# Context of an attention layer from the keys times x, with the folded value and output weights applied behind, instead of from values made first

## The chip, the cores and the metric

The kernel runs on one core of one Trainium2 chip. The metric is the device time of one execution in microseconds (us), the median of several runs. The engines are called PE (TensorE, matrix products), DVE (VectorE), ACT (ScalarE), POOL (GpSimd) and SP (SyncE, which here only issues transfers). All data are float32.

## The reference, cut to what matters

The input is x, 32 pictures of 16 x 16 pixels with 32 channels. Four pairs of layers follow, each with a normalisation over the channels and a residual addition. The change is in the first layer alone, a linear attention with 4 heads of 32 channels. In the notation of the kernel, for one picture, with `xn` the normalised x of 256 tokens x 32 channels:

```
k = softmax over the tokens of (xn @ w_k)         # 256 x 128
q = softmax over the channels of a head of (xn @ w_q)
v = xn @ w_v / 256                                # 256 x 128
context[h] = k[h].T @ v[h]                        # 32 x 32 for each head
y = q @ (context, head by head) / sqrt(32) @ w_out + b_out
```

The rest of the layers (a spectral filter layer, a triangle product, two scans, two recurrences and a mixture of experts) comes behind and is not touched. The preparation of the spectral filters, however, is interleaved with the attention and shares its engines.

## The kernel before

The 32 pictures lie as 8 groups of 4: a partition is one channel of one of four pictures (q = 0 to 3), and a row of 2048 elements holds 8 groups x 256 tokens. The attention works on chunks of 512 columns (2 groups); there are 4 chunks (j), and for each chunk 4 units (u = 4 j + q), one for each q, so 16 units. A unit is two pictures.

The value weights and the output weights are folded once into `wvo`, per q a 128 x 128 block in which only the rows of q are not zero. The softmax of the keys is divided out late, in v_ctx.

Every engine has its own instruction queue, written in the order of the code, and waits on named semaphores. All four loops run over turns i = 0, 1, 2, ... and in a turn treat several units, each at another step:

- PE in turn i: the key projection of unit i (`attn_proj`, bank 0), the transposes of the exponentials of unit i-1 (`attn_mid`, L768, bank 3), the query projection of unit i (bank 2) and the values of unit i (bank 1), both in `attn_q_v`, the context of unit i-2 (`attn_ctx`, L780, bank 6), and once for every four units the output product of a whole chunk (`attn_out`, turns 6, 10, 14, 18).
- DVE in turn i: v_k (L1612, the maximum of the keys of unit i), v_qw of unit i-1 (L1630 to L1635), v_q (L1619 to L1625, ends with the signal `q_shift`), v_ctx of unit i-2 (L1640 to L1645).
- ACT in turn i: a_q of unit i-1 (L1294), a_kn of unit i-1 (L1300, copies the transposed keys to SBUF), a_k (L1279, the exponential), filter work, a_v (L1288, copies the values out of bank 1), a_y when a chunk is done (L1304).
- POOL: q_normalise (L582) and the spreading of the filters (L590).

The filters (`filters(m)`, 16 of them, banks 4 and 5) are put into the turns 5 to 15: two in each of the turns 5 to 9 (one behind the query product, here called A, one behind the context, here called B), one, an A, in each of the turns 10 to 15. Filter A and B use the same banks: the next starts on PE when ACT has copied the last one out (`a_filters`, L1308, L1312, L1313).

PE matmuls are recorded in the trace at L666 when they go through the helper `full`; for float32 each appears as two records. The names tell them apart: `wvo,xn` are the values, `xn,sb_w_attn` the projections, `arena` 64*32 the filters.

Of the kernel before, what the change touches and what calls it, by code (L numbers as in the profile page):

```python
# [107 lines left out]
def build(nc, force_steps=False, **d):  # L108
    x, out = d["x"], d["out"]
    with ExitStack() as ctx:  # L110
# [273 lines left out]

        kE = buf(BANK)
        kN = buf(BANK)
        vo = buf(BANK)
        qb = buf(BANK)
        qe = buf(BANK)
        qn = buf(BANK, QN)  # L390
# [271 lines left out]
        def _(pe):  # L662
# [80 lines left out]
                    pe.wait_ge(S("ln_logged"), 3)  # L743
                    pe.wait_ge(S("wvo"), 1)

            def attn_q_v(u):
                j, q = divmod(u, NQ)
                if u >= 1:
                    pe.wait_ge(S("q_shift"), u)
                full(bank[:, 2, :], wq[:, q, :], flat(xn, j)).then_inc(S("q_ps"), 1)  # L750
                for m in filter_turn(u, 0):
                    filters(m)
                if u >= 1:
                    pe.wait_ge(S("v_sb"), u)
                for i in range(4):
                    last = full(bank[:, 1, i * P:(i + 1) * P], xn[:, j * BANK + i * P:j * BANK + (i + 1) * P],
                                wvo[:, q, :])
                last.then_inc(S("v_ps"), 1)

            def attn_mid(u):  # L760
                pe.wait_ge(S("k_exp"), u + 1)
# [6 lines left out]
                    last = pe.transpose(bank[:, 3, i * P:(i + 1) * P], kE[:, u % 2, i * P:(i + 1) * P], ident)  # L768
                last.then_inc(S("k_tr"), 1)

            def attn_ctx(u):
                pe.wait_ge(S("k_rows"), u + 1)
                pe.wait_ge(S("v_sb"), u + 1)
                if u >= 1:
                    pe.wait_ge(S("ctx_sb"), u)
                for g in range(2):
                    for half in range(2):
                        for h in range(HEADS):
                            cols = slice((2 * g + half) * P + C * h, (2 * g + half) * P + C * h + C)
                            last = mm(bank[C * h:C * h + C, 6, g * C:(g + 1) * C], kN[:, u % 2, cols], vo[:, u % 2, cols],  # L780
                                      start=(half == 0), stop=(half == 1))
                last.then_inc(S("ctx_ps"), 1)

            def attn_out(j):
# [13 lines left out]
                ln_centre(pe, CH + j, flat(yb, j))  # L798

            for i in range(U + 3):  # L800
                if i < U:
                    attn_proj(i)
                if i == FILT_FROM - 2:
                    filter_lags()
                if 0 <= i - 1 < U:
                    attn_mid(i - 1)
                if i == FILT_FROM - 1:
                    filter_spectra()
                if i < U:
                    attn_q_v(i)  # L810
                if 0 <= i - 2 < U:
                    attn_ctx(i - 2)
                if i == U:
                    pe.wait_ge(S("filt_sb"), C // 2)
                    keep_busy(BUSY_DRAIN, 4)
                if i >= 3 and (i - 3) % NQ == NQ - 1:
                    attn_out((i - 3) // NQ)
                for m in filter_turn(i, 1):
                    filters(m)
                if i == U:  # L820
                    centre_y(0)
                if i == U + 1:
                    pe.wait_ge(S("filt_sb"), C // 2)
                    centre_y(1)
                    ln_spread(pe, CH)
# [409 lines left out]
        def _(act):  # L1235
# [45 lines left out]
                                          accum_out=kz[:, 2 * u + g:2 * u + g + 1])  # L1281
                last.then_inc(S("k_exp"), 1)

            def a_v(u):
                act.wait_ge(S("v_ps"), u + 1)
                if u >= 2:
                    act.wait_ge(S("ctx_ps"), u - 1)
                act.activation(vo[:, u % 2, :], bank[:, 1, :], ACT.Copy).then_inc(S("v_sb"), 1)  # L1288

            def a_q(u):  # L1290
                act.wait_ge(S("q_shift"), u + 1)
                if u >= 2:
# [3 lines left out]
            def a_kn(u):  # L1296
                act.wait_ge(S("k_tr"), u + 1)
                if u >= 2:
                    act.wait_ge(S("ctx_ps"), u - 1)
                act.activation(kN[:, u % 2, :], bank[:, 3, :], ACT.Copy).then_inc(S("k_rows"), 1)  # L1300

            def a_y(j):
# [13 lines left out]
            for i in range(U + 3):  # L1316
# [13 lines left out]
                    a_filters(m)  # L1330
                if i == 0:
                    ln_rstd(act, 3)
                if i < U:
                    a_v(i)
                if i == 1:
                    filter_setup()
                if i in (SCALE_FROM, SCALE_FROM + 1):
# [224 lines left out]
        def _(dve):  # L1562
# [64 lines left out]
            def v_qw(u):  # L1627
# [5 lines left out]
                if u >= QN:  # L1633
# [2 lines left out]
                              qrz[:, u % 2, :].rearrange("p (k o) -> p k o", o=1).to_broadcast([P, 16, 32]))\  # L1636
                    .then_inc(S("q_weight"), 1)

            def v_ctx(u):
                link(dve.reciprocal(rkz[:, 2 * u:2 * u + 2], kz[:, 2 * u:2 * u + 2]))  # L1640
                dve.wait_ge(S("ctx_ps"), u + 1)
                if u >= 2 * NQ:
                    dve.wait_ge(S("attn_ps"), u // NQ - 1)
                rz = rkz[:, 2 * u:2 * u + 2].rearrange("p (g o) -> p g o", o=1).to_broadcast([P, 2, C])
                dve.tensor_tensor(cwt[:, u % (2 * NQ), :, :], bank[:, 6, 0:2 * C].rearrange("p (g c) -> p g c", g=2), rz,  # L1645
                                  ALU.mult).then_inc(S("ctx_sb"), 1)

            for i in range(U + 2):
                if i < U:
                    v_k(i)  # L1650
                if i == 0:
                    apply_x(1)
                    apply_x(2)
                if 0 <= i - 1 < U:
                    v_qw(i - 1)
                if i < U:
                    v_q(i)
                if i == 0:
                    apply_x(3)
                if 0 <= i - 2 < U:  # L1660
                    v_ctx(i - 2)
# [455 lines left out]
```

## Time and profile before

| what | us |
|---|---|
| median of 3 runs | 355.37 |
| lowest and highest | 354.14, 356.04 |
| the profiled execution's own time | 356.39 |
| its span in the trace | 354.6 |

The profiled execution is one single execution. Its own time is 1.8 us longer than its span, which runs from the first to the last instruction of the trace. The attention stretch is the part of the span from 14 to about 104 us. Changes worked out from the trace are differences of starts.

### The profile page before, as it was taken

What the parts mean: (1) busy time and instruction counts of PE and PEld (TensorE: products, weight loads), DVE (VectorE), ACT (ScalarE), POOL (GpSimd) and SP (SyncE); (2) the same over time, 40 slices, a digit from 0 to 9 for tenths busy, and PEclk for the clock granted to TensorE, in tenths of its full rate; (3) what the DMA queues carried; (4) which work ended last, traced back from release to release, by engine and by line L of the source; (5) the groups of instructions that cost most, each with busy time, mean ns of one, the idle gap of its engine ahead of it and who ended that gap; (6) DMA issues with size and microseconds to landing.
All of it is one profiled execution on the core that took longest, in us unless ns stands there. A gap on an engine that the chain in (4) does not pass through costs nothing.

```text
span 354.6 us, 9939 instructions
## 1 busy us (share of the span) xinstructions
PE 321.2 (91%) x4254; PEld 220.6 (62%) x4254; DVE 213.9 (60%) x458; ACT 191.2 (54%) x417; POOL 72.9 (21%) x79
## 2 busy tenths in 40 slices
PE   6978999999999899989887999979999989998990
PEld 2445665656655788956655537957756757763980
DVE  5689957879974732134876766343437353444993
ACT  2898779898868530014395355654345425323650
POOL 4027688877660000100000000000003000000100
PEclk9999999999999999969999999999999999999996
DMA  7970000000007000003000000000000000000004
GB/s 219 151 213 4 2 2 2 4 4 2 5 22 157 2 4 4 4 3 62 2 0 2 2 0 3 0 5 2 2 0 2 0 2 2 3 2 1 2 0 121
DMA packets 7572, 8.99 MB, mean 25 GB/s; under 512 B 3856, under 2 KB 6816, under 8 KB 7200
## 3 DMA queue, kind: packets, MB, share of 16 engines
q1 hardware_dynamic: 5862, 7.28, 9.5%
q10 hardware_dynamic: 1664, 1.05, 1.0%
q8 instruction: 35, 0.57, 0.7%
q14 instruction: 11, 0.09, 0.1%
HBM read 5.70 MB, written 1.05 MB: 19 GB/s over the span
## 4 chain that ended last, share of the span: by engine, by line
PE 68%; DVE 12%; ACT 9%; issue 4%; DMA 4%; SPq 2%; DVEq 0%; ACTq 0%
PE bank L666 28%; PE bank L1125 6%; PE bank L286 6%; PE bank L1039 4%; PE bank L1050 4%; PE bank L280 4%; DMA arena<-in_w_spec 4%; PE bank L867 2%; PE bank L891 2%; PE bank L303 2%; SPq L530 2%; PE bank L1016 1%; PE bank L780 1%; PE bank L768 1%; PE bank L965 1%
## 5 line engine op out<-in xcount | busy, mean ns | idle before, releaser
L343 ACT ACTIVATE sq<-bank 128x512 f32<-128x512 f32 x33 | 19.5, 591 | 41.1 <-PE bank L280 30.4
L349 ACT ACTIVATE lnv<-bank 128x512 f32<-128x512 f32 x33 | 19.7, 596 | 39.3 <-PE bank L286 39.2
L666 PE MATMUL bank<-xn,sb_w_attn 128*128 128x512 f32 x64 | 34.5, 621 | 3.2 <-DVE attn_scratch L1625 1.8
L286 PE MATMUL bank<-sq,sb_consts 128*128 128x512 f32 x66 | 34.2, 608 | 0.4 <-ACT sq L343 0.4
L590 POOL COPY arena<-arena 64x512 f32<-64x512 f32 (+1 forms) x32 | 33.0, 1105 | 5.4 <-ACT arena L1313 4.6
L1125 PEld LDWEIGHTS bank<-arena,sb_w_late 128*128 128x128 f32 x180 | 23.5, 191 | 10.2 <-DVE arena L1923 6.7
L666 PE MATMUL bank<-arena 64*32 64x256 f32 (+4 forms) x450 | 25.6, 389 | 2.2 <-ACT arena L1313 1.3
L582 POOL TENSOR_TENSOR attn_scratch<-attn_scratch 128x512 f32<-128x512 f32 x16 | 20.4, 1272 | 33.2 <-DVE attn_scratch L1635 33.2
L1050 PE MATMUL bank<-arena,sb_w_late 128*128 128x128 f32 x136 | 26.4, 277 | 0.0
L1039 PE MATMUL bank<-arena,sb_consts 128*128 128x128 f32 x136 | 26.1, 276 | 0.0
L1125 PE MATMUL bank<-arena,sb_w_late 128*128 128x128 f32 (+1 forms) x180 | 25.8, 280 | 0.2 <-DVE arena L334 0.2
L1455 ACT ACTIVATE arena<-bank 128x128 f32<-128x128 f32 x68 | 18.9, 277 | 12.6 <-PE bank L1050 12.5
L1923 DVE SCALAR_TENSOR_TENSOR arena<-bank,xn 128x128 f32<-128x128 f32 x30 | 8.8, 292 | 26.3 <-PE bank L1125 25.6
L666 PEld LDWEIGHTS bank<-arena 64*32 64x32 f32 (+3 forms) x450 | 16.3, 170 | 13.2 <-issue 6.1
L280 PE MATMUL bank<-xQ,sb_consts 128*128 128x512 f32 x36 | 20.4, 661 | 1.6 <-DMA sb_consts<-in_consts 1.4
L1039 PEld LDWEIGHTS bank<-arena,sb_consts 128*128 128x128 f32 x136 | 20.5, 192 | 1.4 <-issue 1.4
L354 ACT ACTIVATE rs<-lnv 128x512 f32<-128x512 f32 x33 | 20.8, 630 | 1.0
L1050 PEld LDWEIGHTS bank<-arena,sb_w_late 128*128 128x128 f32 x136 | 20.6, 192 | 0.2
L666 PE MATMUL bank<-sb_consts 128*128 128x512 f32 (+1 forms) x46 | 19.9, 546 | 0.0
L666 PE MATMUL bank<-arena,attn_scratch 128*32 128x128 f32 (+2 forms) x768 | 17.4, 246 | 2.7 <-issue 2.0
L666 PEld LDWEIGHTS bank<-wvo,xn 128*128 128x128 f32 x128 | 15.9, 191 | 6.1 <-issue 6.1
L666 PEld LDWEIGHTS bank<-arena,attn_scratch 128*32 128x32 f32 (+1 forms) x768 | 15.9, 135 | 4.4 <-issue 3.2
(220 smaller groups left out, 633.7 us busy)
## 6 DMA issues: line engine op xcount, KB each, us to landing
sb_w_late<-in_w_late SPq DMA_DIRECT2D x1, 1100.5 KB, 17.4
arena<-in_w_spec SPq DMA_DIRECT2D x4, 256.0 KB
arena<-arena SPq DMA_DIRECT2D x4, 256.0 KB, 4.2
arena<-fourier SPq DMA_DIRECT2D x1, 768.0 KB, 15.3
sb_w_attn<-in_w_attn SPq DMA_DIRECT2D x1, 641.0 KB, 7.6
xR<-in_x ACTq DMA_DIRECT2D x4, 128.0 KB, 3.2
xR<-in_x SPq DMA_DIRECT2D x4, 128.0 KB, 3.9
arena<-arena SPq DMA_DIRECT2D x4, 128.0 KB, 2.5
```

Of the source, the lines that this page charges most:

```text
L280: pe.matmul(bank[:, centre_bank(i), :], centre, src, start=True, stop=True).then_inc(S("ln_centred"), 1)
L286: pe.matmul(bank[:, var_bank(i), :], mean32, sq[:, i % 2, :], start=True, stop=True)\
L343: act.activation(sq[:, i % 2, :], bank[:, centre_bank(i), :], ACT.Square).then_inc(S("ln_squared"), 1)
L349: act.activation(lnv[:, i % 2, :], bank[:, var_bank(i), :], ACT.Ln, bias=LN_EPS[norm_of(i)])\
L354: act.activation(rs[:, i % 2, :], lnv[:, i % 2, :], ACT.Exp, scale=-0.5).then_inc(S("ln_rstd"), 1)
L582: link(pool.tensor_tensor(qn[:, u % QN, :], qe[:, u % 2, :], qn[:, u % QN, :], ALU.mult))
L590: pool.tensor_copy(w_f[w_][to, m::C // 2, :, :], turned[to, w_, m % TURNS, :, :].rearrange("p k (n i) -> p k n i", i=FI))\
L666: return mm(ps, lhsT, rhs, start=True, stop=True)
L1039: mm(place(s, h), ident, z_[:, h, s % RES, :, :], start=True, stop=False)
L1050: mm(place(s_, h), rvt[i], before(h, s_ % RES), start=False, stop=True)\
L1125: last = mm(bank[:, 4 + h % 2, B * lo:B * hi], band[i][:, w, :], carry[:, h - 1, w + lo:w + hi, :], start=(w == 1), stop=(w == 2), skip_gr ...
L1455: act.activation(y_[:, h, s_ % RES, 1:PASS + 1, :], bank[:, 4 + h + 2 * (s_ % 2), 0:PASS * HALF].rearrange("p (n g) -> p n g", g=HALF), AC ...
```

## The change

The context k.T @ (xn @ W) is computed as (k.T @ xn) @ W. The values are never made. For this xn is needed with the tokens on the partitions: once per chunk four 128 x 128 transposes on PE turn it (bank 1), and DVE copies it into the new buffer `xt` (`v_xt`). For each unit `attn_kx` multiplies xn (32 columns, the channels of the unit's q) by the transposed keys into bank 1, DVE copies the 64 x 128 result into `kx` (`v_kx`), and `attn_ctx` multiplies it by `wvo`, with 64 rows (the two groups of the unit) and 64 columns.

`attn_kx` of unit i-2 stands at the head of PE's turn i, ahead of the key projection; `v_kx` stands at the head of DVE's turn i, ahead of v_k; `v_xt` stands in every fourth turn behind v_q. `a_v` on ACT is gone.

```
-        vo = buf(BANK)
+        xt = buf(BANK)
+        kx = buf(P)
...
-            def attn_q_v(u):
+            def attn_q(u):
...
                 full(bank[:, 2, :], wq[:, q, :], flat(xn, j)).then_inc(S("q_ps"), 1)
+                if q == 0:
+                    if u == 0:
+                        pe.wait_ge(S("consts_in"), 16)
+                    else:
+                        pe.wait_ge(S("kx_sb"), u - 1)
+                    for i in range(4):
+                        last = pe.transpose(bank[:, 1, i * P:(i + 1) * P], xn[:, j * BANK + i * P:j * BANK + (i + 1) * P], ident)
+                    last.then_inc(S("xt_ps"), 1)
                 for m in filter_turn(u, 0):
                     filters(m)
-                if u >= 1:
-                    pe.wait_ge(S("v_sb"), u)
-                for i in range(4):
-                    last = full(bank[:, 1, i * P:(i + 1) * P], xn[:, j * BANK + i * P:j * BANK + (i + 1) * P],
-                                wvo[:, q, :])
-                last.then_inc(S("v_ps"), 1)
...
+            def attn_kx(u):
+                j, q = divmod(u, NQ)
+                pe.wait_ge(S("k_rows"), u + 1)
+                pe.wait_ge(S("xt_sb"), min(CH, (u + 1) // NQ + 1))
+                if u >= 1:
+                    pe.wait_ge(S("kx_sb"), u)
+                for half in range(2):
+                    for g in range(2):
+                        at_ = (2 * g + half) * P
+                        last = mm(bank[C * g:C * g + C, 1, 0:P], xt[:, j % 2, at_ + C * q:at_ + C * q + C],
+                                  kN[:, u % 2, at_:at_ + P], start=(half == 0), stop=(half == 1), skip_group_check=True)
+                last.then_inc(S("kx_ps"), 1)
+
             def attn_ctx(u):
-                pe.wait_ge(S("k_rows"), u + 1)
-                pe.wait_ge(S("v_sb"), u + 1)
+                pe.wait_ge(S("kx_sb"), u + 1)
                 if u >= 1:
                     pe.wait_ge(S("ctx_sb"), u)
-                for g in range(2):
-                    for half in range(2):
-                        for h in range(HEADS):
-                            cols = slice((2 * g + half) * P + C * h, (2 * g + half) * P + C * h + C)
-                            last = mm(bank[C * h:C * h + C, 6, g * C:(g + 1) * C], kN[:, u % 2, cols], vo[:, u % 2, cols],
-                                      start=(half == 0), stop=(half == 1))
+                for h in range(HEADS):
+                    of_h = slice(C * h, C * h + C)
+                    last = full(bank[of_h, 6, 0:2 * C], kx[0:2 * C, u % 2, of_h], wvo[0:2 * C, 0:2, of_h])
                 last.then_inc(S("ctx_ps"), 1)
...
             for i in range(U + 3):
+                if 0 <= i - 2 < U:
+                    attn_kx(i - 2)
                 if i < U:
                     attn_proj(i)
...
-            def a_v(u):
-                act.wait_ge(S("v_ps"), u + 1)
-                if u >= 2:
-                    act.wait_ge(S("ctx_ps"), u - 1)
-                act.activation(vo[:, u % 2, :], bank[:, 1, :], ACT.Copy).then_inc(S("v_sb"), 1)
...
             def a_kn(u):
                 act.wait_ge(S("k_tr"), u + 1)
                 if u >= 2:
-                    act.wait_ge(S("ctx_ps"), u - 1)
+                    act.wait_ge(S("kx_ps"), u - 1)
...
+            def v_kx(u):
+                dve.wait_ge(S("kx_ps"), u + 1)
+                dve.tensor_copy(kx[0:2 * C, u % 2, :], bank[0:2 * C, 1, 0:P]).then_inc(S("kx_sb"), 1)
+
+            def v_xt(j):
+                dve.wait_ge(S("xt_ps"), j + 1)
+                dve.tensor_copy(xt[:, j % 2, :], bank[:, 1, :]).then_inc(S("xt_sb"), 1)
...
             for i in range(U + 2):
+                if 0 <= i - 2 < U:
+                    v_kx(i - 2)
                 if i < U:
                     v_k(i)
...
                 if i < U:
                     v_q(i)
+                if i < U and i % NQ == 0:
+                    v_xt(i // NQ)
```

## Rows read from the trace of the kernel before

**Rows 1.** The page's first part: engine, busy us, share of the span, instructions.

```profile
PE 321.2 (91%) x4254; PEld 220.6 (62%) x4254; DVE 213.9 (60%) x458; ACT 191.2 (54%) x417; POOL 72.9 (21%) x79
```

**Rows 2.** The page's fourth part, the chain that ended last, by engine.

```profile
PE 68%; DVE 12%; ACT 9%; issue 4%; DMA 4%; SPq 2%; DVEq 0%; ACTq 0%
```

**Rows 3.** Grouped lines by form, 14 to 104 us: the value matmuls.

```profile
L666 PE MATMUL bank<-wvo,xn 128*128 128x128 f32 x128 | 18.0, 284 | 0.0
```

**Rows 4.** In order of time, one-filter turns: start us, us, engine, line, operation.

```profile
82.30 0.22 DVE L1645 TENSOR_TENSOR attn_scratch<-bank,attn_scratch 128x64 f32<-128x64 f32 x1
82.46 0.60 PE L768 MATMUL bank<-sb_consts,attn_scratch 128*128 128x128 f32 x4
...
82.66 0.69 DVE L1612 TENSOR_REDUCE attn_scratch<-bank 128x2 f32<-128x512 f32 x1
...
82.89 1.02 PE L666 MATMUL bank<-xn,sb_w_attn 128*128 128x512 f32 x2
...
83.85 0.90 PE L666 MATMUL bank<-arena 64*32 64x256 f32 x20
...
84.89 1.16 PE L666 MATMUL bank<-wvo,xn 128*128 128x128 f32 x8
...
86.37 1.13 PE L666 MATMUL bank<-xn,sb_w_attn 128*128 128x512 f32 x2
...
87.54 0.69 DVE L1612 TENSOR_REDUCE attn_scratch<-bank 128x2 f32<-128x512 f32 x1
...
98.20 0.69 DVE L1612 TENSOR_REDUCE attn_scratch<-bank 128x2 f32<-128x512 f32 x1 [1.04 <-PE bank L666]
```

**Rows 5.** In order of time, two-filter turns 8 and 9.

```profile
60.80 0.91 PE L666 MATMUL bank<-arena 64*32 64x256 f32 x20
...
62.06 0.39 ACT L1308 ACTIVATE arena<-bank 64x128 f32<-64x128 f32 x1
...
63.58 0.91 PE L666 MATMUL bank<-arena 64*32 64x256 f32 x20 [0.18 <-ACT arena L1313]
...
64.64 1.13 PE L666 MATMUL bank<-xn,sb_w_attn 128*128 128x512 f32 x2
...
66.99 0.90 PE L666 MATMUL bank<-arena 64*32 64x256 f32 x20
```

**Rows 6.** In order of time: filters A and B of turn 6, B of turn 7.

```profile
47.20 0.89 PE L666 MATMUL bank<-arena 64*32 64x256 f32 x19
...
50.64 0.91 PE L666 MATMUL bank<-arena 64*32 64x256 f32 x20
...
57.41 0.90 PE L666 MATMUL bank<-arena 64*32 64x256 f32 x20 [0.77 <-ACT arena L1313]
```

**Rows 7.** In order of time, turns 4 and 5 on DVE, and filter A of turn 5.

```profile
34.43 0.22 DVE L1645 TENSOR_TENSOR attn_scratch<-bank,attn_scratch 128x64 f32<-128x64 f32 x1
34.57 0.68 DVE L1612 TENSOR_REDUCE attn_scratch<-bank 128x2 f32<-128x512 f32 x1
...
38.60 0.69 DVE L1625 TENSOR_TENSOR attn_scratch<-bank,attn_scratch 128x512 f32<-128x512 f32 x1
...
39.54 0.68 DVE L1612 TENSOR_REDUCE attn_scratch<-bank 128x2 f32<-128x512 f32 x1
...
41.02 0.91 PE L666 MATMUL bank<-arena 64*32 64x256 f32 x20 [0.32 <-issue]
```

**Rows 8.** In order of time: 32 matmuls of 128*32 with 128 columns.

```profile
119.14 1.95 PE L666 MATMUL bank<-arena,attn_scratch 128*32 128x128 f32 x64 [0.63 <-DVE attn_scratch L1677]
```

**Rows 9.** Near the kernel's end: PE's gap, and two windows of 1 us (busy us, PEclk, DMA).

```profile
348.19 0.19 PE L666 MATMUL bank<-sb_consts,arena 128*1 128x1 f32 x2 [3.25 <-DVE arena L1892]
```

```profile
348.00:349.00 1.00, 0.19 (x2) 0.08 (x2) 0.72 (x4) 0.00 (x0) 0.00 (x0) 1.00 0.90 239
349.00:350.00 1.00, 0.00 (x0) 0.00 (x0) 0.59 (x2) 0.00 (x0) 0.00 (x0) 0.58 1.09 352
```

More of the change, by code:

```diff
@@ L809, in _ @@
                 if i < U:
-                    attn_q_v(i)
+                    attn_q(i)
                 if 0 <= i - 2 < U:
@@ L1332, in _ @@
                     ln_rstd(act, 3)
-                if i < U:
-                    a_v(i)
                 if i == 1:
```

## The prediction

> **What bounds the kernel now.** I read the page first, then the grouped lines of the attention stretch (14 to 104 us), then its instructions in order of time, since the change touches nothing behind it. TensorE (PE) is busy 91% of the span, VectorE (DVE) 60% [rows 1], and the chain that ended last is PE for 68% [rows 2]. That average invites "take work from PE, gain time". The stretch itself says three different things; the reader is to see them in the starts of successive turns of the loop.
>
> In a turn with one filter (turns 10 to 15) PE runs without a gap: 4.88 us from one v_k (DVE L1612) to the next, 82.66 to 87.54 [rows 4]. Of it the values and the context take 84.89 to 86.37, 1.48 us; mid (L768) 0.43, the query product 0.96, the filter 1.04. But DVE is nearly full too: v_ctx starts at 82.30, its successor can start 0.14 after such a start (34.43 to 34.57 [rows 7]), and v_k starts at 82.66: 0.22 us of slack. DVE alone would need 4.66 us.
>
> In a turn with two filters (5 to 9) neither is the limit: filter A starts on PE at 60.80, ScalarE (ACT) takes it up at 62.06, filter B, which needs the bank back, starts at 63.58, and the next filter A at 66.99 [rows 5]. A to B is 2.78 us, PE to ACT to PE; B to A is 3.41 us of PE work alone (filter 1.06, projection, mid, query). The values and the old context lie in the A-to-B part, where PE would otherwise wait for ACT.
>
> In turns 0 to 4 DVE and ACT set the pace: v_ctx, v_k and the rest follow each other [rows 7].
>
> **What goes, and what it is worth.** The four value matmuls (128 records in 16 turns, 18.0 us counted with overlap [rows 3]) and the sixteen small context matmuls: 1.48 us of a PE turn [rows 4]. ACT loses a_v; it waits for filters at that point, so this is worth nothing, and two of its waits (a_q, a_k) come from DVE. Where PE sets the turn, what is gained stops at DVE's limit.
>
> **What comes.** (1) attn_kx: four 128x32 matmuls of 128 columns, in two column groups. The nearest row is 32 matmuls of that shape, four groups at a time, in 1.95 us [rows 8]: 0.24 for each round. Two rounds are 0.49 us. If the two pairs overlapped fully, 0.25; if nothing overlapped, four rounds, 0.98. No row separates what the change of tile shape before and behind it costs; I add a little and take K = 0.55, near the row. The place matters more: kx stands ahead of the projection, so in two-filter turns it lies in the B-to-A part, which has no slack.
>
> The Trainium skill, TensorEngine Tiling (Array Packing), "Key Properties", says that changing the tiling mode drains the engine. By it K would be the two rounds plus two drains, which the trace does not separate; without any drain, at 0.49, the sum below falls by 0.4 us.
>
> (2) The new context: four matmuls of 64 rows and 64 columns, one round in the filter's own 64x32 mode; half of a 128-column round with a little over, C = 0.15 (0.1 to 0.25).
>
> (3) Turning x: four 128x128 transposes in four turns, as mid: 0.43 each time (82.46 to 82.89 [rows 4]).
>
> (4) v_kx on DVE, 64x128. A 128x64 takes 0.14 of DVE's time [rows 7], a 128x512 0.68: by the slope, 0.21 (0.14 to 0.30). v_xt, 128x512: 0.65, four times.
>
> (5) A wait: kx(u) may not write bank 1 until v_xt has drained it. In turn 5 kx(3) waits for v_xt(1), which stands behind v_q(4) on DVE; in turns 9 and 13 the same with v_xt(2), v_xt(3). Queued behind the waiting kx on PE are the projection, mid and the query; v_k waits for the projection, and no other DVE work can pass it.
>
> **The sum**, by starts.
>
> Turns 3 and 4: v_kx twice, +0.42; in turn 4 the query product is still on PE behind the spectra, so v_q(4) had some slack on DVE, and I let 0.14 of the 0.42 arrive (0 to 0.42). q_shift(4) ended at 38.60 + 0.69 = 39.29 [rows 7], so now 39.43. Then v_xt(1) to 40.08, kx(3) (K), projection; from a projection's start to v_k is 1.17 (86.37 to 87.54 [rows 4]). v_k(5) comes at 41.8 instead of 39.54. On PE filter A of turn 5 follows the projection by 0.97 + 0.43 + 0.96: 40.1 + 0.55 + 2.36 = 43.0 instead of 41.02: **+2.0**.
>
> Filter A of turn 5 to that of turn 10: kx adds K to the B-to-A part ahead of turns 6, 8, 9 and 10, 4 x 0.55 = +2.2. The one ahead of turn 7 is free: filter B of turn 6 to B of turn 7 took 6.77 (50.64 to 57.41 [rows 6]) against 3.41 + 2.78 = 6.19, because ACT had a_y in between by its order; 0.58 covers K. The turned x at turn 8: +0.43. kx(7) after v_xt(2): v_xt ends about when filter B does, +0.1. The output product of turn 6 vanishes in the A-to-B wait: 47.20 to 50.64 is 3.44 [rows 6], becomes 2.78: -0.66. **+2.1**.
>
> Turn 14 has one filter and an output product. v_k(13) to v_k(15) was 98.20 - 87.54 = 10.66 [rows 4], so 5.78 for this turn, 0.90 more than a plain one; PE can hide that now, and the turn becomes DVE's 4.87 (below): **-0.9**.
>
> Turn 10 is built alike. PE: 1.05 + 0.15 + 0.90 + 0.55 + 1.17 = 3.82 from filter A to v_k(11). Before, filter A of turn 10 stood 6.18 behind that of turn 9 (66.99 [rows 5]) at 73.17, and v_k(11) came one turn ahead of 82.66, at 77.78: 4.61. **-0.8**.
>
> Plain one-filter turns: DVE 4.66 + 0.21 = 4.87 against 4.88: **0**. PE's 0.8 us per turn is lost as idle time.
>
> Turn 12 to 13, the same wait without other cover: v_k(13) comes at q_shift(12) + 0.65 + 0.05 + 0.55 + 1.17 = 2.42 instead of 0.25 + 0.21 = 0.46: **+1.95**. Behind the last unit v_kx(14) fills an idle moment, v_kx(15) adds **+0.1**.
>
> Sum: 2.0 + 2.1 - 0.8 - 0.9 + 1.95 + 0.1 = +4.45 us, on the profiled execution's 356.39 (span 354.6). The median shown is 355.37, 1.0 lower; a shift of a stretch carries over unchanged: **359.8 us**, 1.2% slower.
>
> Bounds: K enters seven times (ahead of the projections of turns 5, 6, 8, 9, 10, 11, 13). At 0.25 the sum is 2.35, at 0.98 it is 4.45 + 3.0 + 0.4 = 7.85, since the cover ahead of turn 7 is then used up. v_kx between 0.14 and 0.30 enters six times: -0.4 to +0.5. The likeliest case so spans 357.3 to 363.7; a K near 0.98 needs that nothing overlaps, and the 1.95 us row speaks against it.
>
> The Trainium skill, same page, "PSUM Bottleneck", warns that a faster TensorE leaves the PSUM copy as the limit and wants both engines on it; here one copy moves from ACT to DVE. The trace agrees as far as DVE's 0.22 us of slack goes [rows 4, 7]; by that rule alone the turn would stay near 4.88 us.
>
> **Rivals.**
>
> *PE is the bound everywhere (faster).* PE sheds 16 x (1.48 - 0.55 - 0.15) - 4 x 0.43 = 10.8 us; if all of it came off the end, 344.6 us. For it: 91% busy, 68% of the chain. Against: DVE's 0.22 us of slack, and ACT in the filter loop. It decides only if DVE could take v_kx and v_xt in time that I count as busy. Chance 0.10, with everything down to 353.6.
>
> *The wait for v_xt is covered (no change).* If PE and DVE made up the chunk boundaries in turns 5 and 13 (2.0 - 0.42 and 1.95), 3.5 of 4.45 goes, and with K at 0.40 another 1.0: about 355.3. The price turns on where v_xt sits, behind v_q in program order, so I give it 0.10.
>
> *TensorE's clock falls.* Before both boundary waits PE idles some 3 us: behind q_shift(11) it has 0.86 + 0.43 + 1.05 + 0.15 = 2.5 us of work, and v_xt(3) ends 4.87 + 0.65 = 5.5 us behind that signal. Near the end of the kernel PE idles 3.25 us, is still at full clock in 348 to 349, and is at 0.58 in 349 to 350 [rows 9]: a gap of this size was survived, one us more with nearly no work was not. At 1.2 GHz projection, mid and query (2.4 us) take twice as long; two falls cost 2.4 each, less what hides, say 4 together: 359.8 + 4 = 364. Chance 0.15. The Trainium skill, TensorE: Matmul & The Clock Gate, "Part 1", has the clock fall to half when the array idles; by it this rival would be the rule at a long gap, and the 3.25 us row does not decide it.
>
> *The likeliest, as summed:* 0.65.
>
> **How the numbers follow.** A measurement of this kernel tells 0.5% (1.8 us) from no change. Faster takes the first rival, 0.10. Within 0.5% takes most of the second and the thin low end of the likeliest, 0.11. The rest, 0.79, is slower. Low end 356.3, which leaves out the two favourable rivals' better part (about 0.12), high end 364.0, which takes half of the clock's case in (about 0.08 left out).
>
> **What would show it.** v_k to v_k 4.9 us in turns 11 and 13, DVE with no idle time; some 6.8 us from v_k(12) to v_k(13), PE waiting for v_xt there and in turn 5; A to B 2.78 us with PE waiting for ACT; B to A longer by K; the output product gone from turns 6, 10, 14; the granted clock at 1.00 up to the end of the stretch; nothing changed behind it but its start. The prediction is wrong if K is not near 0.55, if v_kx costs DVE far more than 0.21, if v_xt ends early enough to be hidden, or if the clock falls.

## The result: 360.4 us, 1.4% slower, and the profile after

| | before | changed |
|---|---|---|
| median | 355.71 us (354.14 to 356.57, 4 runs) | 360.35 us (359.07 to 362.93, 4 runs) |
| profiled execution: own time, span | 356.39, 354.6 | 362.93, 360.7 |
| mean granted clock in it | 0.983 | 0.973 |

The ratio is 1.0145, with a 95% interval from 1.0078 to 1.0211; it is formed from the single executions, and the two medians are 4.64 us or 1.3% apart. The forecast was 359.8 us, range 356.3 to 364.0. Here and below, an execution more than 1.5% above the fastest of its kernel counts as slow and enters the medians but not the ratios, which concerns two of six in the repeat of the changed kernel (364.16 and 364.57 us), three of twelve in f1, one in f3 and one of the kernel before beside g1 and g2.

The profiled execution of the changed kernel is the slowest of its four, with the lowest clock: the others took 359.07 us at 0.986, 360.25 at 0.984 and 360.45 at 0.982. What this one trace shows is therefore more than the median moved, and below I take apart what belongs to the change and what to the clock.

The page's first part, and the chain by engine:

```profile
span 360.7 us, 9208 instructions
PE 316.5 (88%) x3886; PEld 212.2 (59%) x3886; DVE 219.8 (61%) x478; ACT 182.9 (51%) x401; POOL 73.3 (20%) x79
...
PE 66%; DVE 13%; ACT 8%; issue 6%; DMA 4%; SPq 2%; DVEq 0%; ACTq 0%
```

TensorE (PE) lost 4.7 us of busy time and 368 instructions against [rows 1], ScalarE (ACT) 8.3 us; VectorE (DVE) gained 5.9. The kernel became slower with less work on its busiest engine. The chain holds 6% of "issue" where it held 4% [rows 2]: time in which PE waits at a place where the profile finds no late releaser.

The grouped lines of 14 to 112 us, by form: the new product of keys and x, its copy, and the copy of the turned x.

```profile
L783 PE MATMUL bank<-attn_scratch 128*32 128x128 f32 x120 | 9.9, 287 | 5.8 <-issue 5.2 <-ACT attn_scratch L1308 0.6
...
L1647 DVE COPY attn_scratch<-bank 64x128 f32<-64x128 f32 x15 | 4.2, 277 | 6.2 <-PE bank L783 6.2
L1651 DVE COPY attn_scratch<-bank 128x512 f32<-128x512 f32 x4 | 2.7, 681 | 0.0
```

They come in place of the value matmuls [rows 3]. The 5.8 us of idle time of PE ahead of the first group is the main reading: 5.2 of it are two waits of 2.4 and 2.8 us.

**The two-filter turn**, in order of time (to set beside [rows 5]): start us, us, engine, line, operation, and the idle time before it.

```profile
58.24 0.91 PE L667 MATMUL bank<-arena 64*32 64x256 f32 x20
...
61.00 0.90 PE L667 MATMUL bank<-arena 64*32 64x256 f32 x20 [1.54 <-ACT arena L1321]
...
62.05 0.63 PE L783 MATMUL bank<-attn_scratch 128*32 128x128 f32 x8
...
62.61 1.12 PE L667 MATMUL bank<-xn,sb_w_attn 128*128 128x512 f32 x2
...
65.40 0.89 PE L667 MATMUL bank<-arena 64*32 64x256 f32 x19
...
68.15 0.90 PE L667 MATMUL bank<-arena 64*32 64x256 f32 x20 [1.54 <-ACT arena L1321]
...
72.11 0.90 PE L667 MATMUL bank<-arena 64*32 64x256 f32 x20
```

Filter A (58.24) to filter B (61.00) is 2.76 us, as before (2.78), but PE waits 1.54 of them for ACT, where it waited 0.18. So what the values freed there is pure idle time. B (68.15) to A (72.11) is 3.96 instead of 3.41: kx has put itself in, as the rows 62.05 to 62.61 show it one turn earlier. In the turn before (61.00 to 65.40, 4.40) the turned x adds its 0.43.

**The first boundary**, turn 5 (to set beside [rows 7]), and the granted clock around it (windows of 2 us; busy us of PE, PEld, DVE, ACT, POOL, then PEclk, DMA share and GB/s):

```profile
39.38 0.68 DVE L1651 COPY attn_scratch<-bank 128x512 f32<-128x512 f32 x1
...
40.16 0.63 PE L783 MATMUL bank<-attn_scratch 128*32 128x128 f32 x8 [2.41 <-issue]
...
40.72 2.03 PE L667 MATMUL bank<-xn,sb_w_attn 128*128 128x512 f32 x2
...
42.79 0.69 DVE L1618 TENSOR_REDUCE attn_scratch<-bank 128x2 f32<-128x512 f32 x1 [1.68 <-PE bank L667]
...
44.76 0.90 PE L667 MATMUL bank<-arena 64*32 64x256 f32 x20
```

```profile
38.00:40.00 2.00, 0.00 (x0) 0.00 (x0) 1.94 (x4) 0.50 (x1) 1.82 (x2) 1.00 0.00 0
40.00:42.00 2.00, 1.84 (x10) 1.08 (x11) 0.64 (x4) 0.13 (x1) 1.33 (x1) 0.70 0.00 0
42.00:44.00 2.00, 2.00 (x6) 1.19 (x5) 1.21 (x2) 0.35 (x1) 0.00 (x0) 0.50 0.00 0
```

DVE copies the turned x at 39.38; kx starts as that ends, 0.1 us later, and PE has stood still for 2.41 us. Then the clock is at half (0.50, which is 1.2 GHz), and the projection takes 2.03 us where it took 1.13 [rows 4]. Two effects: the wait, and the clock behind it.

**The one-filter turns and the second boundary** (to set beside [rows 4]):

```profile
87.23 0.27 DVE L1647 COPY attn_scratch<-bank 64x128 f32<-64x128 f32 x1
...
87.43 0.67 DVE L1618 TENSOR_REDUCE attn_scratch<-bank 128x2 f32<-128x512 f32 x1
...
91.74 0.68 DVE L1651 COPY attn_scratch<-bank 128x512 f32<-128x512 f32 x1
...
92.52 1.07 PE L783 MATMUL bank<-attn_scratch 128*32 128x128 f32 x8 [2.77 <-issue]
...
95.63 0.69 DVE L1618 TENSOR_REDUCE attn_scratch<-bank 128x2 f32<-128x512 f32 x1 [1.72 <-PE bank L667]
```

The copy of kx starts at 87.23 and v_k at 87.43: it costs DVE 0.20 us. v_k(11) to v_k(12) is 4.86 us (82.57 to 87.43), v_k(12) to v_k(13) is 8.20.

**Where 8.7 us at the transform became 6.** The big product of [rows 8] starts 8.72 us later, and the stretch behind it gives some of that back. In the profiled execution of the kernel before:

```profile
154.84 3.54 PE L280 MATMUL bank<-xQ,sb_consts 128*128 128x512 f32 x4
...
161.36 1.13 PE L286 MATMUL bank<-sq,sb_consts 128*128 128x512 f32 x2
```

and of the changed one:

```profile
127.86 1.96 PE L667 MATMUL bank<-arena,attn_scratch 128*32 128x128 f32 x64 [0.63 <-DVE attn_scratch L1695]
...
162.85 2.38 PE L280 MATMUL bank<-xQ,sb_consts 128*128 128x512 f32 x4
...
168.12 1.13 PE L286 MATMUL bank<-sq,sb_consts 128*128 128x512 f32 x2
```

The kernel before is at half clock between 151 and 158 us, the changed one for a shorter time, between 160 and 164. Behind that the shift is 6.8 us, and at PE's last product (348.19 [rows 9], now 354.23) 6.0. The change doesn't touch this stretch, so its end tells less of the change than the start of the big product does.

### The profile page after: what moved, and what is told of

The parts are those of the page before. It is cut to its first block, busy times and chain, and to the rows that moved or that the text cites. A ratio compares the mean times of both kernels' runs of the same rounds, so it can differ in the third digit from the quotient of the medians.

```text
span 360.7 us, 9208 instructions
## 1 busy us (share of the span) xinstructions
PE 316.5 (88%) x3886; PEld 212.2 (59%) x3886; DVE 219.8 (61%) x478; ACT 182.9 (51%) x401; POOL 73.3 (20%) x79
## 4 chain that ended last, share of the span: by engine, by line
PE 66%; DVE 13%; ACT 8%; issue 6%; DMA 4%; SPq 2%; DVEq 0%; ACTq 0%
PE bank L667 27%; PE bank L1139 6%; PE bank L286 6%; DMA arena<-in_w_spec 4%; PE bank L1053 4%; PE bank L1064 4%; PE bank L280 4%; PE bank L881 2%; PE bank L905 2%; PE bank L783 2%; PE bank L303 2%; SPq L531 2%; PE bank L771 1%; DVE arena L1885 1%; PE bank L1030 1%
## 5 line engine op out<-in xcount | busy, mean ns | idle before, releaser
L667 PE MATMUL bank<-xn,sb_w_attn 128*128 128x512 f32 x64 | 37.8, 675 | 3.9 <-DVE attn_scratch L1631 1.9
L280 PE MATMUL bank<-xQ,sb_consts 128*128 128x512 f32 x36 | 19.2, 624 | 0.6 <-DVE xQ L1827 0.2
L1618 DVE TENSOR_REDUCE attn_scratch<-bank 128x2 f32<-128x512 f32 x16 | 11.0, 686 | 9.7 <-PE bank L667 9.7
```

Source lines behind the costliest of these rows:

```text
L280: pe.matmul(bank[:, centre_bank(i), :], centre, src, start=True, stop=True).then_inc(S("ln_centred"), 1)
L667: return mm(ps, lhsT, rhs, start=True, stop=True)
```

## The experiments

Each was timed in five rounds, beside runs of the kernel before on the same chip. The kernel before has one median for the repeat and e1 to e3, one for f1 to f4 and one for g1 and g2.

| kernel | median us | kernel before | ratio, 95% interval |
|---|---|---|---|
| the changed kernel again | 361.46 | 355.19 | 1.0128 (1.0065 to 1.0191) |
| e1: turned x in bank 7 | 356.66 | 355.19 | 1.0049 (1.0012 to 1.0085) |
| e2: turned x copied by ACT | 356.38 | 355.19 | 1.0028 (0.9998 to 1.0058) |
| e3: PE kept busy in the waits | 359.08 | 355.19 | 1.0118 (1.0071 to 1.0165) |
| f1: e1 and e2 together | 357.62 | 355.24 | 1.0031 (0.9990 to 1.0072) |
| f2: f1, kx in the wait for ACT | 355.68 | 355.24 | 1.0013 (0.9979 to 1.0048) |
| f3: f2, copy of kx by ACT | 355.09 | 355.24 | 0.9976 (0.9943 to 1.0010) |
| f4: changed kernel, kx twice | 366.76 | 355.24 | 1.0300 (1.0243 to 1.0358) |
| g1: g2 with useless matmuls | 355.57 | 354.76 | 1.0019 (0.9982 to 1.0057) |
| g2: f3, tail reordered | 353.42 | 354.76 | 0.9964 (0.9934 to 0.9994) |

### The changed kernel again: is the fall of the clock part of it?

> The changed kernel once more, beside the three variants, for their comparison. Expected 4 to 5 us above the kernel before (ratio 1.011 to 1.015). If the fall of TensorE's clock in turns 5 and 13 is a matter of the run and not of the program, this profile may show one fall or none, and its v_k(13) then comes nearer to 6.8 us behind v_k(12) than the 8.2 us of the first profile.

The profiled execution took 360.80 us at a mean clock of 0.983. Its first boundary:

```profile
39.97 0.63 PE L783 MATMUL bank<-attn_scratch 128*32 128x128 f32 x8 [2.41 <-issue]
...
42.88 0.90 PE L667 MATMUL bank<-arena 64*32 64x256 f32 x20
```

```profile
40.00:42.00 2.00, 2.00 (x15) 1.27 (x16) 0.79 (x3) 0.00 (x0) 1.14 (x1) 1.00 0.00 0
...
90.00:92.00 2.00, 1.33 (x9) 0.97 (x10) 1.09 (x4) 0.63 (x1) 1.41 (x2) 0.56 0.00 0
```

The same wait of 2.41 us, and this time the clock stays at 1.00 behind it: filter A at 42.88 instead of 44.76. At the second boundary, where PE waits 2.77 us as before, it falls again. One kernel, one wait, both outcomes.

Each execution has its mean clock on record, so executions at like clocks can be set side by side. Medians in us, with the number of executions: the kernel before as timed beside the repeat, the eight executions of the changed kernel that enter its two ratios, and the six of e3 below.

| mean clock | before | changed | e3 |
|---|---|---|---|
| 0.991 to 0.992 | 353.13 (5) | 358.11 (1) | 357.64 (2) |
| 0.986 to 0.988 | 355.19 (11) | 359.03 (2) | 359.19 (3) |
| 0.983 to 0.985 | 356.28 (6) | 360.53 (2) | 361.22 (1) |
| 0.973 to 0.982 | none | 362.12 (3) | none |

At like clocks the change costs 3.8 to 5.0 us, and e3 4.0 to 4.9; the sum was 4.45. But three of the eight lie at clocks that none of the 23 of the kernel before has.

### e3: the waits filled

```
+ if i in (5, 13):
+     if i == 13:
+         pe.wait_ge(S("attn_y"), 2)
+     for _ in range(3):
+         full(bank[:, 7, 2 * C:BANK], ident, consts[:, 0:BANK - 2 * C])
  if 0 <= i - 2 < U:
      attn_kx(i - 2)
```

> The changed kernel with three more matmuls of 448 columns, of no use, ahead of kx in turns 5 and 13, in the time in which PE waits for v_xt. The wait stays, the clock should not fall: this measures the clock's share alone. If the clock costs 1.7 us in turn 5 and 2.2 us in turn 13, as read from the first profile of the changed kernel, v_k(12) to v_k(13) is 6.8 us and v_k(5) 41.9, and the time is 1 to 3 us below the changed kernel's (part of it comes back later in the stretch of the narrow matmuls around 160 us, where the clock falls in the kernel before too). If the clock fell only in that one execution, the time is the changed kernel's within 0.5 us.

```profile
85.59 0.67 DVE L1623 TENSOR_REDUCE attn_scratch<-bank 128x2 f32<-128x512 f32 x1
...
89.90 0.68 DVE L1656 COPY attn_scratch<-bank 128x512 f32<-128x512 f32 x1
...
90.69 0.63 PE L783 MATMUL bank<-attn_scratch 128*32 128x128 f32 x8 [0.31 <-issue]
...
92.41 0.69 DVE L1623 TENSOR_REDUCE attn_scratch<-bank 128x2 f32<-128x512 f32 x1 [0.77 <-PE bank L667]
```

```profile
90.00:92.00 2.00, 1.69 (x11) 0.83 (x11) 1.16 (x4) 0.63 (x1) 1.48 (x2) 1.00 0.00 0
```

The clock stays at 1.00 through both boundaries and on to 349 us, so this trace is the change without the clock. v_k(12) to v_k(13) is 6.82 us with full clock and 8.20 without: 1.95 of the excess over 4.87 is the wait on the copy of the turned x, and 1.4 is the clock. The starts of v_k and of the transform's big product, in us from the span's start:

| | v_k(5) | v_k(10) | v_k(12) | v_k(13) | v_k(15) | transform |
|---|---|---|---|---|---|---|
| before | 39.54 | 71.99 | 82.66 | 87.54 | 98.20 | 119.14 |
| changed | 42.79 | 77.64 | 87.43 | 95.63 | 106.20 | 127.86 |
| e3 | 41.69 | 75.80 | 85.59 | 92.41 | 102.11 | 123.74 |
| e3 less before | 2.15 | 3.81 | 2.93 | 4.87 | 3.91 | 4.60 |
| the forecast's running sum | 2.26 | 4.1 | 3.3 | 5.25 | 4.35 | 4.45 |

The last column agrees, but behind the transform the two executions can't be compared: e3 has no fall of the clock there and the kernel before has one of 7 us, so PE's last product is only 0.7 us later than before (348.92 against 348.19).

The ratios, 1.0118 for e3 and 1.0128 for the changed kernel beside it, can't be told apart, as if filling the waits gained nothing. The medians are 2.4 us apart, but that rests on the two executions that the ratio leaves out, those at the lowest clocks (0.972 and 0.970). Six executions each don't decide it, so how much of the median is the clock isn't settled by e3.

### e1 and e2: the wait taken away in two ways

e1 writes the turned x into bank 7, so that kx needn't wait until the next chunk's has been copied. In it the turned x of chunk 0 overwrites the centred x of chunk 3, so chunk 3 is computed from other numbers.

```
- last = pe.transpose(bank[:, 1, i * P:...], ...)
+ last = pe.transpose(bank[:, 7, i * P:...], ...)
- pe.wait_ge(S("xt_sb"), min(CH, (u + 1) // NQ + 1))     # in attn_kx
+ pe.wait_ge(S("xt_sb"), j + 1)
```

> The turned x goes to bank 7 instead of bank 1, so kx(3), kx(7) and kx(11) no longer wait for v_xt of the next chunk; v_xt stays on DVE. Theory (the wait for v_xt costs the time, at full clock and by the clock): v_k(5) comes at about 40.5 instead of 42.8 us, v_k(12) to v_k(13) takes 4.87 + 0.65 = 5.5 us instead of 8.2, PE never idles 2.4 us in the stretch and the granted clock stays at 1.00; the time falls by 2.6 us plus what the clock had cost, to 356 to 357.5. Rival 1 (the waits are a symptom, DVE's added copies are the cost): v_k(5) and v_k(13) hardly move, time 359 to 361. Rival 2 (all is PE work added in the two-filter turns): 4 x 0.55 remains and the boundary gives under 1 us, time above 358.5.

v_k(12) to v_k(13) is 5.44 us instead of 6.8, the median is 356.66 and the ratio 1.0049. The copy still takes DVE 0.6 us. PE waits at neither boundary, but v_k(5) comes at 42.63 and not at 40.5, and the clock does not stay at 1.00: it is at half at 27 to 33 us, 47 to 50 and 109 to 112. This profiled execution is the slowest of the twelve of e1 (359.50 us).

e2 leaves bank and wait as they are, and gives the copy to ACT, ahead of its filters.

```
- v_xt(i // NQ)                                          # DVE
+ act.wait_ge(S("xt_ps"), j + 1)                         # ACT, before a_filters
+ act.activation(xt[:, j % 2, :], bank[:, 1, :], ACT.Copy).then_inc(S("xt_sb"), 1)
```

> The copy of the turned x out of bank 1 is made by ACT, ahead of its filter copies, instead of by DVE behind v_q; the bank and the wait of kx stay. Theory: the wait is over before PE reaches it, and DVE is rid of 0.65 us in turns 4 and 12, so v_k(12) to v_k(13) is 4.9 us and v_k(5) about 40.0; the time is that of the bank 7 variant less 1.0 us, 355 to 356.5. In turn 8 ACT takes 0.6 us more in a filter loop that it shares with PE; the added 0.43 us of transposes covers most of it. Rival (the wait itself, wherever the copy is, costs): time stays at 359 or more.

```profile
85.21 0.67 DVE L1624 TENSOR_REDUCE attn_scratch<-bank 128x2 f32<-128x512 f32 x1
...
90.05 0.67 DVE L1624 TENSOR_REDUCE attn_scratch<-bank 128x2 f32<-128x512 f32 x1
```

The turn across the second boundary is 4.84 us, a plain turn, where e3 has 6.82; the turn across the first, v_k(4) to v_k(5), is 4.95 us where e3 has 6.81 and the kernel before 4.97. So 1.9 and 2.0 us at the boundaries were the place of v_xt in DVE's order. But the clock fell elsewhere:

```profile
43.77 1.54 PE L667 MATMUL bank<-arena 64*32 64x256 f32 x20 [1.55 <-ACT arena L1325]
```

```profile
44.00:46.00 2.00, 2.00 (x36) 0.87 (x29) 0.23 (x2) 0.15 (x1) 1.84 (x2) 0.50 0.00 0
```

v_k(5) to v_k(6) became 8.55 us where e3 has 6.74: 1.8 of what e2 had won went there in this execution, and a second fall followed at 105 to 109 us. In f1, both edits together (the first chunk's turned x in bank 1), the clock fell in the stretch at 103 to 107 us alone:

> Both remedies for the chunk boundary together: the turned x goes to bank 7 (chunk 0's to bank 1) and ACT copies it, so kx neither waits for that copy nor does DVE make it. The base for the next two. Theory: nothing is left to gain beyond the variant with the copy on ACT alone, 356.4 within 1 us; v_k(12) to v_k(13) 4.85 us. Rival (the remaining 1 us above the kernel before is still a rest of the wait): time 355.2 or less.

Its ratio, 1.0031, is that of e2, and its boundary turns are e2's (4.83 and 4.84 us): with the copy on ACT nothing waits long for bank 1 any more, and the other bank adds nothing. Its median, 357.62, is 1.2 us above the 356.4 expected.

### f4: the price of kx

```
- for half in range(2):
+ for half in (0, 1, 0, 1):
```

> The changed kernel with the four matmuls of kx made twice over (the second pass overwrites the first), to measure K where it stands. Theory: each pass is two rounds, 0.49 us; a two-filter turn goes from 6.72 to 7.21, and K enters seven times, so the time is 3.4 us above the changed kernel (about 364 to 365), plus 0.3 where the cover of turn 7 is used up. Rival (the pairs do not overlap, a pass is 0.98): 7 us more. Rival (kx is hidden under waits): under 1 us more.

```profile
61.47 1.07 PE L783 MATMUL bank<-attn_scratch 128*32 128x128 f32 x16
...
62.47 1.13 PE L667 MATMUL bank<-xn,sb_w_attn 128*128 128x512 f32 x2
```

From kx to the projection is 1.00 us, where it was 0.56 (62.05 to 62.61); a two-filter turn, v_k(7) to v_k(8), is 7.16 (56.47 to 63.63) against 6.72 (57.05 to 63.77). A pass of two rounds is 0.44 us in the middle of work of its own shape, and 0.56 by itself: some 0.1 us is what surrounds it. The median is 5.3 to 6.4 us over the two of the changed kernel (361.46 and 360.35, timed apart from it), more than the 3.4 to 3.7 expected. By starts, the transform comes 5.73 us later than in e3 (129.47 against 123.74). The boundary turn is 8.89 us (88.62 to 97.51) with the clock at half at 93 to 97 us: 2.07 more than e3, of which 0.44 is the pass, if it costs there what it costs elsewhere, and 1.6 the clock. The pass then makes 4.1 us: 0.42 to 0.45 in each of the seven turns from v_k(4) to v_k(11), 0.44 at the boundary, 0.17 from v_k(14) to v_k(15), and 0.46 in the tail behind v_k(15). The prediction counts K in seven of these places; the turn from v_k(6), whose cover is used up, the one from v_k(14) and the tail come on top.

### f2, f3, g2: kx where PE has time

f2 moves kx behind filter A, into PE's wait for ACT, and the context one turn on; on DVE, v_ctx(i-3) goes ahead of v_q and v_kx(i-2) behind it.

```
  attn_q(i)                     # projection, query, filter A
- attn_ctx(i - 2)
+ attn_ctx(i - 3)
+ attn_kx(i - 2)                # was ahead of attn_proj(i)
```

> As the one before, and kx of unit i-2 moves from the head of PE's turn, ahead of the projection, to behind filter A, where PE waits for ACT; the context product comes one turn later (unit i-3, also behind filter A). Theory (K = 0.55 costs only because of its place): a two-filter turn goes from 6.72 back to 6.17 us, four times, 2.2 us in all, one-filter turns stay at DVE's 4.85; time 354 to 355. Rival (the added PE work costs wherever it is, or the clock takes back what is gained, since PE idles no less): time within 0.5 us of the one before.

```profile
65.73 0.69 DVE L1627 TENSOR_REDUCE attn_scratch<-bank 128x2 f32<-128x512 f32 x1 [1.11 <-PE bank L667]
...
66.92 0.91 PE L667 MATMUL bank<-arena 64*32 64x256 f32 x19
...
68.08 0.63 PE L785 MATMUL bank<-attn_scratch 128*32 128x128 f32 x8
...
69.69 0.90 PE L667 MATMUL bank<-arena 64*32 64x256 f32 x20 [0.98 <-ACT arena L1328]
...
71.91 0.69 DVE L1627 TENSOR_REDUCE attn_scratch<-bank 128x2 f32<-128x512 f32 x1 [0.80 <-PE bank L667]
```

kx at 68.08 lies now between filter A (66.92) and B (69.69), which stand 2.77 us apart all the same, with 0.98 us still idle. The turn is 6.18 us (65.73 to 71.91), the turn before the change (6.19). The others are 6.39, 6.73 and 6.65, with ACT's a_y in the second and the turned x in the third, and v_k(10) stands at 71.91, where it was 71.99 before the change and 75.80 in e3. But the one-filter turns take 4.85 to 5.33 us instead of 4.84 to 4.94, and the tail from v_k(15) to the transform is 24.2 us instead of e3's 21.6, with the clock at half at 104 to 108. So the transform starts at 121.60, hardly ahead of f1's 121.83: in this pair of traces what the two-filter turns won was lost behind them. The median is 355.68 us, above the 354 to 355 expected, and the ratio 1.0013; its interval and that of f1 cover each other.

f3 gives the copy of kx to ACT as well.

```
- v_kx(i - 2)                                            # DVE
+ a_kx(i - 2)                                            # ACT, behind a_filters of A
```

> As the one before, and ACT copies kx out of its bank (in the place where it once copied the values) instead of DVE. Theory (DVE sets the one-filter turns): v_k to v_k in turns 11 to 15 goes from 4.85 to 4.65 us, and turns 3 and 4 lose 0.2 each; time 1.2 to 1.8 us below the one before, about 353. Rival (ACT takes longer for 64x128 and delays the filter loop): two-filter turns grow beyond 6.2 us and the time does not fall.

The median is 355.09 us where about 353 was expected, and the ratio 0.9976, its interval just reaching 1. Two of the five one-filter turns are 4.81 and 4.84 us where 4.65 were expected, and the other three, 5.05 to 5.32, are no shorter than in f2; so DVE's own work is not the whole of such a turn any more. In the 4.81 us turn DVE waits 0.19 us ahead of v_ctx for its own reciprocal; what else stands in the way no experiment separates. ACT's copies delay nothing: the two-filter turns are those of f2.

In the tail of f3 the last v_ctx stand behind v_qw, and a context product waits 0.88 us for one of them. g2 puts them ahead of it from turn 16 on:

```
+ if U <= i:
+     v_ctx(i - 3)
  if 0 <= i - 1 < U:
      v_qw(i - 1)
```

> As the version with kx behind filter A and its copy on ACT, and behind the last unit v_ctx runs ahead of v_qw, so that the context products of units 14 and 15 and the centring behind them start earlier. From v_k(15) to the first spectral transform the kernel before took 20.9 us and the version without this change 22.6; expected 21.0 to 21.5, and the median 1 to 1.5 us below 355.1, so 353.6 to 354.1. Rival (that stretch is longer for the clock and not for the order): no change.

```profile
span 351.9 us, 9212 instructions
PE 312.1 (89%) x3886; PEld 209.7 (60%) x3886; DVE 214.2 (61%) x458; ACT 187.0 (53%) x421; POOL 73.1 (21%) x79
```

353.42 us (351.19 to 354.20, 12 runs) against 354.76: 0.36% faster than the kernel before, the interval just clear of 1, and the transform starts at 118.84 instead of 119.14. The tail is 21.68 us, expected 21.0 to 21.5. It does the same arithmetic as the changed kernel. PE's busy time is 9.1 us below [rows 1], and 1.3 us came off the median.

### g1: can useless work hold the clock?

```
+ for _ in range({2: 1, 3: 1, 5: 1, 7: 1, 9: 1, 11: 1, 13: 1, 15: 1, 16: 1}.get(i, 0)):
+     keep_busy(1, 7, BANK if i in (2, 3, 5, 7, 9) else 256)
```

> The version below with nine matmuls of no use (512 columns in turns 2, 3, 5, 7, 9, 256 columns in turns 11, 13, 15, 16) behind kx, where PE waits. Theory (what is left over the arithmetic is TensorE's clock, which falls somewhere in the stretch in most executions because PE now idles): the executions lie nearer to each other, the mean granted clock is 0.987 or more, and the median is 1 to 2 us below the version without them, 352 to 353. Rival (the extra matmuls lie in the way, or the clock falls elsewhere): equal or slower.

355.57 us, slower than g2 on the same chip (353.42). Its mean clock over the twelve executions was 0.986, no better than g2's 0.988, and in the profiled executions neither has a fall in the attention stretch. There g1's transform starts 2.1 us after g2's. 1.1 of it arise behind v_k(2), where a transfer of weights landed later (ACT takes it up at 24.01 instead of 22.92 us), which is no work of the fillers; 0.6 behind v_k(4), where PE works without a gap ahead of v_q and a useless matmul lies in the way. The medians are 2.15 us apart as well; how much of that is the fillers' is not shown. The clock was not the thing to buy here, or not at this price.

## Why the prediction was right, and where it was not

**Held.**

- *The wait for v_xt.* kx(3) and kx(11) start 0.1 us behind the copy of the turned x; v_k(5) at 41.69 with full clock (forecast 41.8), v_k(12) to v_k(13) 6.82 (6.8). e2 took the wait away by moving the copy alone, and the turn fell to 4.84. The rival in which it is covered is out.
- *K = 0.55.* 0.56 from kx to the projection. Turns with two filters 6.72 instead of 6.18, and f4 adds 0.44 for a second pass. The Trainium skill, TensorEngine Tiling (Array Packing), "Key Properties", has a change of tiling mode drain the engine; the trace fits it, with some 0.1 us of difference between a pass amid its own shape and one between other shapes, though nothing separates the drain from other costs of the ends.
- *C = 0.15.* Filter with context is 1.16 us (83.76 to 84.92, turn 11), the filter alone was 1.04 [rows 4]: 0.12.
- *The turned x, 0.43:* turn 8 to 9 took 7.15 instead of 6.72.
- *v_kx 0.21:* 0.20. *DVE as the limit of a one-filter turn:* forecast 4.87, measured 4.86. This is where the rival "PE is the bound everywhere" ends, which promised 344.6 us; PE has 0.8 us less to do in that turn (1.48 less 0.56 and 0.12), and the turn didn't move. With both copies on ACT (f3, g2) and kx behind filter A the same turn is 4.81 and 4.82, so even then almost nothing comes off.
- *Turn 10:* v_k(10) to v_k(11) 4.93 instead of 5.79, -0.86 (forecast -0.8). *Turn 14:* v_k(13) to v_k(15) 9.70 in e3 instead of 10.66, -0.96 (forecast -0.9).

**Missed.**

- *"The granted clock at 1.00 up to the end of the stretch."* In the profiled execution it is at half behind both boundary waits. That was the rival with a chance of 0.15 and 4 us, and the chance was too low: in the three traces with the boundary waits left empty (the changed kernel, its repeat, f4) four of the six waits, 2.3 to 2.8 us long, were followed by half clock. Its mechanism happened: filter A of turn 5 1.9 us late (44.76 against 42.88), turns 12 to 15 another 2.2, 4.1 us at the transform. At the end less is seen of it, since the later fall was longer in the kernel before: 2.0 to 2.7 us come back. The repeat with the same 2.41 us wait kept its clock at the first boundary, so this differs from execution to execution, and the forecast treated it as a case that is there or not. The 3.25 us row from the kernel's end, on which I leaned, was one sample of such a chance. The median's share of it stays open. 4.64 us was measured and 4.45 is the sum without the clock; executions at like clocks are 3.8 to 5.0 us apart, but three of eight of the changed kernel are at lower clocks than any of the kernel before. So the mechanism of the sum held, and that the median came within 0.6 us of 359.8 is in part luck (the repeat's is 361.46).
- *The tail, +0.1.* From v_k(15) to the transform it is 21.63 us in e3 (21.66 in the changed kernel) instead of 20.94: +0.7. In the changed kernel, the contexts of the last two units and kx(15) between them:

```profile
111.19 0.32 PE L667 MATMUL bank<-wvo,attn_scratch 64*32 64x64 f32 x8 [1.43 <-DVE attn_scratch L1647]
...
113.35 0.63 PE L783 MATMUL bank<-attn_scratch 128*32 128x128 f32 x8
...
114.37 0.32 PE L667 MATMUL bank<-wvo,attn_scratch 64*32 64x64 f32 x8 [0.38 <-DVE attn_scratch L1647]
```

  and in the kernel before:

```profile
103.09 0.46 PE L780 MATMUL bank<-attn_scratch 128*32 128x32 f32 x32 [0.52 <-DVE attn_scratch L1645]
...
105.51 0.46 PE L780 MATMUL bank<-attn_scratch 128*32 128x32 f32 x32
```

  The first of the two stands 4.99 us behind v_k(15), before 4.89: its wait of 1.43 us lies where PE had the values to do. From it to the second is 3.18 us instead of 2.42, for kx(15) and the 0.38 us of waiting for its copy. The sum counted the copy, with 0.1, and left out K here; f4, whose tail is 0.46 longer with kx made twice, shows that K counts. The order on DVE matters in the tail too: putting v_ctx ahead of v_qw there (g2 against f3) made it 21.68 us instead of 22.64.
- *Turns 0 to 2* stand in the sum at nothing, without a reason given. In e3 v_k(1) is 0.61 us late, for v_xt(0), and v_k(2) 0.80, with v_kx(0). Luck covered it: in turn 2 DVE waits for ACT, which has just turned to weights that a transfer brings (at 23.12 us in the kernel before, 23.03 in e3). First the kernel before, then e3:

```profile
25.86 0.71 DVE L1630 TRANSPOSE_TENSOR_REDUCE attn_scratch<-attn_scratch 128x16 f32<-128x512 f32 x1 [1.39 <-ACT attn_scratch L1294]
```

```profile
25.77 0.71 DVE L1641 TRANSPOSE_TENSOR_REDUCE attn_scratch<-attn_scratch 128x16 f32<-128x512 f32 x1 [0.51 <-ACT attn_scratch L1307]
```

  and v_k(3) is only 0.12 late.
- *Turn 9, +0.1 of waiting:* there was none. *Turns 3 and 4, 0.14 arriving:* v_k(4) is 0.31 late, and v_k(5) 0.1 earlier than forecast. Together with smaller roundings the running sum was 0.3 to 0.4 too high from v_k(10) on, and the tail made it up: the sum of 4.45 against 4.60 is better than its parts.

## What to carry to other kernels

Before taking work from the busiest engine, look at which signal starts the next turn: here the removed matmuls lay where PE waited for ACT or ran beside a nearly full DVE, and the new, smaller one lay in the only part that PE alone set. What is added costs by its place more than by its size; in a two-filter turn the same 0.56 us is free behind filter A and costs 0.54 ahead of the projection (the one-filter turns lost a part of that again), and a copy of 0.68 us behind the wrong neighbour in an in-order queue costs two. And an execution whose clock differs should be compared by turns with one at full clock before its span is explained.

## What the runs showed of the hardware

- A PE gap of 2.41 us was followed by half clock in one execution and by full clock in another, of the same kernel and at the same place. The Trainium skill, TensorE: Matmul & The Clock Gate, "Part 1", has an idle array drop to 1.2 GHz; the trace agrees that it can, with 0.50 in 42 to 44 us, and shows that such a gap does not always lead to it.
- The fall moves. In the attention stretch and its tail the profiled executions show it at 27 to 33, 41 to 44, 44 to 47, 47 to 50, 90 to 98 or 103 to 112 us, and the kernel before, e3, f3, g1 and g2 not at all. Behind the boundary waits of 2.3 to 2.8 us it came four times in six. Behind the wait for v_kx in the tail, 1.4 to 1.9 us where DVE copies kx, it came in e1, e2, f1 and f2, and not in the changed kernel, its repeat and e3. Behind the waits for ACT of 1.5 to 1.8 us in two-filter turns it came twice (e1, e2), in some thirty of them, and once behind such a wait in turn 2 (e1). The kernel before has no gap of PE of 1.2 us or more between 14 and 125 us; the changed kernel has seven.
- DVE and ACT copy the turned x, 128x512 from PSUM, in 0.68 and 0.60 us; a 64x128 copy holds DVE for 0.20 us until its successor starts.
